# A shorter coefficient chain ahead of the second norm, quantised tiles moved behind the mixes, and split waits of the score pairs

### Which function is being tuned?

```python
x = x + attn(xn) + ffn(xn)                  # layer 0
xn = layernorm(x)                           # layer 1
# inside the attention of layer 1, x is xn:
xn2 = ln(xn, ln1_g, ln1_b); xp = shift(xn2) # shift by one token
k = (xn2*mix_k + xp*(1-mix_k)) @ Wk
v = (xn2*mix_v + xp*(1-mix_v)) @ Wv
r = sigmoid((xn2*mix_r + xp*(1-mix_r)) @ Wr)
...
# the ternary block of layer 1:
x_int = clip(round(xn / scale), -127, 127)
y = (x_int * scale) @ (ternary_weight - 1).T + bias
```

### Which lines change?

GpSimd computes the factor of the two norms as (var*(1+eps) + eps^2)^(-1/2), releases ScalarE with that factor and its offset after four instructions, and computes the quantiser's coefficients afterwards, behind a semaphore of their own. In the second half the two transposes of the normalised tiles go to two of the four accumulation banks, after the first of the six attention steps at u = 35; the quantised tiles are written at u = 38 and transposed at u = 40 and 42, inside the projections. The input of the r projection moves to another buffer, its first half is mixed with the first half of the others, and the projections wait for the second half of their own input. In chunks after the first, each score matmul now waits for the exponential of its own half, where one wait for both stood ahead of the pair.

```diff
-    xk, xv, xr, rwT = [H[:, 4096 * i:4096 * (i + 1)] for i in range(4)]
+    xk, xv, _, rwT = [H[:, 4096 * i:4096 * (i + 1)] for i in range(4)]
+    xr = xnT
...
 # TensorE, step()
-                if G and cc:
-                    e.wait_ge(s_exp, 2 * G)
                 for a in range(2):
-                    if G and not cc:
+                    if G:
                         e.wait_ge(s_exp, 2 * G - 1 + a)
...
 # TensorE, l1_tr()
             if k < 2:
                 e.wait_ge(s_xh, 4 * c + 2 * p + 2)
+                if p:
+                    ps = take_bank(("xh", c, 1, k))[:].bitcast(BF16)
+                    for b in range(8):
+                        t = 4 * k + b // 2
+                        i = e.matmul(ps[:, b * 128:(b + 1) * 128], tokA[b % 2][:, t * 128:t * 128 + 128],
+                                     idb[:], is_transpose=True, start=True, stop=True)
+                    done["xh", c, 1, k] = mark(i)
+                    return
...
 # TensorE, after()
+            now = sched(c, u)
             if u == 35:
-                for k in range(4):
+                for s in now[:1]:
+                    step(c + 1, s)
+                now = now[1:]
+                for k in range(2):
                     l1_tr(c, 1, k)
+            if u in (40, 42):
+                l1_tr(c, 1, 2 + (u - 40) // 2)
...
 # TensorE, k/v/r projections
-                    e.wait_ge(s_mix, 6 * c + (3, 4, 6)[m])
+                    e.wait_ge(s_mix, 6 * c + 4 + m)
...
 # VectorE, mixes()
             mix(p, xk, CMK)
             mix(p, xv, CMV)
-            if p:
-                mix(0, xr, CMR)
-                mix(1, xr, CMR)
+            mix(p, xr, CMR)
...
 # VectorE, after()
-            if u == 34:
+            if u == 35:
+                for k in range(2):
+                    l1_evac(c, 1, k)
+                mixes(c, 1)
+            if u == 38:
                 xq2(c, 1, 0)
                 xq2(c, 1, 1)
-            if u == 35:
-                for k in range(4):
-                    l1_evac(c, 1, k)
-                mixes(c, 1)
+            if u in (40, 42):
+                l1_evac(c, 1, 2 + (u - 40) // 2)
...
 # GpSimd, l1_chain()
-            rsqrt(a, var, 2)
-            own(e.tensor_tensor(b, var, a, ALU.mult))
-            own(e.tensor_tensor(b, b, a, ALU.mult))
-            rsqrt(f, b, 2)
-            own(e.tensor_tensor(f, f, a, ALU.mult))
+            own(e.tensor_scalar(f, var, 1.0 + EPS, EPS * EPS, ALU.mult, ALU.add))
+            own(e.tensor_tensor(f, f, cst[:, K_NH:K_NH + 2], ALU.pow))
             o = pl[:, 54 + 2 * p:56 + 2 * p]
             own(e.tensor_tensor(o, mean, f, ALU.mult))
-            own(e.tensor_scalar(o, o, -1.0, None, ALU.mult))
+            e.tensor_scalar(o, o, -1.0, None, ALU.mult).then_inc(s_l1c, 1)
+            rsqrt(a, var, 2)
             own(e.tensor_scalar(g, a, wcol[:, C_SI:C_SI + 1], None, ALU.mult))
             o = pl[:, 62 + 2 * p:64 + 2 * p]
             own(e.tensor_tensor(o, mean, g, ALU.mult))
+            e.tensor_scalar(o, o, -1.0, MAGIC, ALU.mult, ALU.add).then_inc(s_l1d, 1)
             own(e.tensor_tensor(b, mean, a, ALU.mult))
             own(e.tensor_scalar(b, b, -1.0, None, ALU.mult))
-            e.tensor_scalar(o, o, -1.0, MAGIC, ALU.mult, ALU.add).then_inc(s_l1c, 1)
```

More of the change, by code:

```diff
@@ L145, in build_nc @@
     s_pq, s_pst = sem("s_pq"), [sem("s_pst0"), sem("s_pst1")]
+    s_l1d = sem("s_l1d")
     s_mm, s_t, s_S, s_av = sem("s_mm"), sem("s_t"), sem("s_S"), sem("s_av")
@@ L394, in after @@
                     y_tr(c, 1, k)
-            for s in sched(c, u):
+            for s in now:
                 step(c + 1, s)
@@ L689, in yh @@
                 e.wait_ge(s_yc, 2 * c + p + 1)
-                e.wait_ge(s_t, tdone["yh", c, 0, 1] if p else tdone["xh", c, 1, 1])
+                if p:
+                    e.wait_ge(s_t, tdone["yh", c, 0, 1])
+                else:
+                    e.wait_ge(s_mm, done["xh", c, 1, 1])
             e.activation(out=tokA[i][:], in_=x1[:, t * D:(t + 1) * D], func=AF.Identity,
@@ L988, in xq2 @@
             if i == 0:
-                e.wait_ge(s_l1c, 2 * c + p + 1)
+                e.wait_ge(s_l1d, 2 * c + p + 1)
             if p:
@@ L1002, in ln_evac @@
         def ln_evac(key, k, p, dst, cg, cb):
-            t_wait(key)
+            if key in done:
+                d = d_wait(key)
+                src, sem_ = Dps[d][:].bitcast(BF16), s_bank[d]
+            else:
+                t_wait(key)
+                src, sem_ = TB[0], s_tev
             for b in range(4):
@@ L1006, in ln_evac @@
                 i = e.tensor_scalar(dst[:, kb, 2 + 256 * p:2 + 256 * p + 256],
-                                    TB[0][:, b * 256:(b + 1) * 256], cols[:, cg + kb:cg + kb + 1],
+                                    src[:, b * 256:(b + 1) * 256], cols[:, cg + kb:cg + kb + 1],
                                     cols[:, cb + kb:cb + kb + 1], ALU.mult, ALU.add)
-            i.then_inc(s_tev, 1)
+            i.then_inc(sem_, 1)
         def l1_evac(c, p, k):
@@ L1031, in mixes @@
                 first_col(c, xln, xcar)
-            e.wait_ge(s_tev, tdone["xh", c, p, 1])
+                e.wait_ge(s_tev, tdone["xh", c, 0, 1])
+            else:
+                k = bank["xh", c, 1, 1]
+                e.wait_ge(s_bank[k % 4], k // 4 + 1)
             join()
```

### Where does the old version spend its time?

How to read it: one execution, slowest core, us unless ns; L and a number is a source line. 1 busy time by engine, 2 the same in 40 slices (tenths; PEclk the granted TensorE clock), 3 DMA queues, 4 the chain that set the end, 5 groups by cost and what they waited for, 6 DMA issues and landing times.

```text
span 4658.5 us, 69617 instructions; the slowest of 8 cores (4635.8 to 4658.5 us)
## 1 busy us (share of the span) xinstructions
PE 4054.2 (87%) x22588; PEld 1683.4 (36%) x22588; DVE 1956.4 (42%) x3073; ACT 2433.1 (52%) x5843; POOL 691.3 (15%) x1060
## 2 busy tenths in 40 slices
PE   4785956899889998899899998899888998899788
PEld 2112522335333353334333353334433353334333
DVE  4553433325542445325552345325452345423552
ACT  3773435744577436645467446654467445673031
POOL 2000201200230012101220021201211012200130
PEclk8557978999899998999899998999999998999899
DMA  6668968764323552254422653245522643235535
GB/s 178 216 195 188 207 137 145 150 223 158 132 88 126 208 186 101 86 200 167 155 96 97 221 177 109 87 167 193 179 92 77 227 167 123 91 137 191 179 122 190
DMA packets 98446, 718.03 MB, mean 154 GB/s; under 512 B 11672, under 2 KB 11720, under 8 KB 22064
## 3 DMA queue, kind: packets, MB, share of 16 engines
q1 hardware_dynamic: 82128, 617.04, 38.0%
q0 software_dynamic: 15968, 96.56, 9.9%
HBM read 715.59 MB, written 69.26 MB: 168 GB/s over the span
## 4 chain that ended last, share of the span: by engine, by line
PE 76%; DVE 7%; DMA 6%; ACT 5%; issue 4%; POOL 1%; another core or an unknown queue 1%; DVEq 0%; ACTq 0%; POOLq 0%; SPq 0%
PE ps L424 10%; PE ps L569 10%; PE ps L551 10%; PE ps L467 9%; PE ps L251 7%; PE ps L265 7%; PE ps L505 7%; PE ps L235 3%; PE ps L522 3%; PE ps L297 3%; PE ps L442 2%; DMA ring<-wb 2%; ACT E L639 2%; DMA wb<-tmp 2%; PE ps L428 2%
## 5 line engine op out<-in xcount | busy, mean ns | idle before, releaser
L639 ACT ACTIVATE E<-ps,mcols 128x512 bf16<-128x512 f32 x2048 | 1385.5, 682 | 728.8 <-PE ps L251 728.7
L251 PE MATMUL ps<-qpk 64*128 64x512 bf16 x2048 | 505.4, 426 | 124.2 <-ACT E L639 119.9
L467 PE MATMUL ps<-ring,H 128*128 128x512 bf16 x2048 | 493.7, 387 | 40.2 <-DMA ring<-wb 40.2
L265 PE MATMUL ps<-E,V 128*64 128x512 bf16 x2048 | 462.1, 448 | 50.9 <-DVE raw L842 50.5
L551 PE MATMUL ps<-H,ring 128*128 128x512 bf16 x2048 | 489.0, 385 | 0.6 <-DMA ring<-wb 0.6
L424 PE MATMUL ps<-ring,xqT 128*128 128x512 bf16 x2048 | 488.1, 381 | 0.9 <-DVE rsT L963 0.9
L569 PE MATMUL ps<-ring,H 128*128 128x512 bf16 x2048 | 467.7, 380 | 0.0
L639 ACT ACTIVATION_READ_ACCUMULATOR E<-ps,mcols 128x1 f32 x2048 | 407.6, 199 | 0.0
L505 PE MATMUL ps<-H,ring 128*128 128x512 bf16 x1536 | 379.6, 394 | 18.9 <-DVE H L1051 8.8
L1333 DVE TENSOR_TENSOR H<-tmp 128x512 bf16<-128x512 f32 x256 | 177.1, 692 | 450.1 <-ACT tmp L807 450.1
L251 PEld LDWEIGHTS ps<-qpk 64*128 64x128 bf16 x2048 | 114.8, 94 | 593.2 <-issue 587.4
(11 more groups left out here) (200 smaller groups left out, 4573.1 us busy)
## 6 DMA issues: line engine op xcount, KB each, us to landing
ring<-wb SPq DMA_DIRECT2D x542, 1024.0 KB, 5.2
wb<-wc POOLq DMA_DIRECT2D x32, 1024.0 KB, 24.9
H<-wl SPq DMA_DIRECT2D x13, 2048.0 KB, 13.9
wb<-tmp POOLq DMA_DIRECT2D x18, 1024.0 KB, 14.3
out<-xA POOLq DMA_DIRECT2D x32, 512.0 KB, 6.7
xA<-x POOLq DMA_DIRECT2D x28, 512.0 KB, 7.1
x<-wl SPq DMA_DIRECT2D x5, 2048.0 KB, 14.5
xA<-wl SPq DMA_DIRECT2D x4, 2048.0 KB, 12.5
```

The source lines that it names most:

```text
L251: e.matmul(Sps[a][:], qv[64 * a:64 * a + 64, pr, kb, :], qv[64 * a:64 * a + 64, pr, 4 * qr:4 * qr + 4, :], start=True, stop=True).then_inc ...
L265: i = e.matmul(Aps[64 * a:64 * a + 64, :], vv[:, pr, kb, 64 * a:64 * a + 64], E[:, es + 512 * a:es + 512 * a + 512], start=(kb == 0), stop ...
L467: ins = e.matmul(pss[b][:], hqT[p][:, fb * 256 + i * 128:fb * 256 + i * 128 + 128], ring[w % RING][:, (fb % 4) * 1024 + hf * 512: (fb % 4) ...
L639: e.activation(out=E[:, es + 512 * a:es + 512 * a + 512], in_=Sps[a][:], func=AF.Exp, scale=1.0 / 32.0, bias=mcols[:, 2 * pr + a:2 * pr + ...
```

### How fast was the old version?

| What | Value |
|---|---|
| median of three timed runs | 4764.35 us |
| lowest and highest timed run | 4671.14 and 4827.53 us |
| time of the profiled execution | 4660.14 us |
| span in its trace (slowest core) | 4658.5 us |
| TensorE matmul busy | 4054.2 us (87%) |
| ScalarE busy | 2433.1 us (52%) |
| VectorE busy | 1956.4 us (42%) |
| GpSimd busy | 691.3 us (15%) |
| TensorE's share of the chain that ended last | 76% |

### Faster or slower?

Run time went down by 1.2%.

The kernel takes 4615.91 us in the median after the change, where the kernel before takes 4665.46 to 4671.14 us. Its ratio to the kernel before is 0.9883, with a 95% interval of 0.986 to 0.9906: 1.2% faster, some 55 us. The forecast was 4580 us (4520 to 4690). Some runs of every kernel here had one die at a lower clock and were up to 13% longer, among them the 4764.35 us given above as the median of the kernel before; all comparisons leave them out. The profiled executions took 4660.14 us before and 4615.91 us after.

What follows compares the result with a forecast made beforehand. TensorE, 87% busy, was taken to bound the kernel. Gains of 84, 12 and 20 us, 116 us in all, less about 30 us, were to bring the profiled 4660.14 us to 4580 us, between 4520 and 4690 us.

Steps and rivals of the forecast that it cites:

- 84 and 20 us less 30: Seven chunks gain 84 us, further burst steps 20 us; about 30 us come off for satisfied waits and VectorE's moved work.
- The stretch itself: From the first half's last ternary matmul to the first k projection, 24.4 us: projections begin 13 us earlier.
- The step that failed: Per chunk: projections 13 us earlier, less 1.2 us for two later transposes; 12 us in each of seven chunks, 84 us.
- The 30 us that the prediction took off: Taken off the 116 us of gains, for satisfied waits between score matmuls and VectorE's work moved into the projections.
- Split waits: Seven further burst steps per chunk gain 0.4 us each, 20 us in all; in the stretch, steps take 1.7 us.
- The strongest way to the other side: Wait inside every score pair stops its two matmuls overlapping: 0.2 us on some 800 steps, 160 us, time about 4710 us.
- The short chain: GpSimd's coefficient chain releases ScalarE after four instructions, about 2 us instead of 5.9 us, before the ternary product ends.
- The last chunk: It has no attention steps and gains about as much as the others from the earlier mixes, 12 us.

### Why the direction was right and the gain smaller

The main cause of the measured 55 us: the stretch between the first half's ternary product and the first k projection shrank as forecast, from 25.0 to 10.3 us in a usual chunk, and 11 us of these 14.7 were given back in other stages, most of it because TensorE ran into work that stands behind VectorE's mixes, the operations that write the inputs of the k, v and r projections. Two such things were found: VectorE's copy of finished attention sums out of PSUM, without which TensorE may not start the next sums, and ScalarE's first exponential of k. With the copy alone put ahead of the mixes the kernel took 4528.12 us and not 4615.91 us, and with that exponential freed of the mixes as well 4516.65 us (on another chip, so that the times alone do not tell these two apart). The k/v/r stage, which the change had lengthened from 61.7 to 67.9 us, went to 66.0 and 63.2 us with them; its old length and the two moved transposes make 62.6 us. (The gain in time is larger than what had been given back: 6.6 us a chunk of it, in W2's second half, the kernel before lost too.)

That the time fell within the stated range is owed to the width of the range: for the first seven chunks the sum had 84 and 20 us less 30, so 74 us, and they gained 30 us (8.2 in the first, 3.6 in each of the six others).

- **The stretch itself.** The prediction had the first k projection start 13 us earlier; it started 14.7 us earlier. Of these, 11.6 us are waits (TensorE idle for 13.9 us before, 2.3 us after) and 3.1 us its own work there: two transposes moved away, and the rest runs faster, since the stretch has 1.3 us at half the clock where it had 20.2 us. The mechanisms acted as described: normalised tiles ready in time, two transposes in 1.07 us without exchange, and the mixes began 6.2 us after the ternary product (1770.64 and 1764.41), where it had been 14.1 us (1251.98 and 1237.85). The two moved transposes cost 0.45 us each in the projections (blocks of 2.94 us where others take 2.49 us), 0.9 us against 1.2 us forecast.
- **The step that failed: "13 us less; the two later transposes give back 1.2 us: 12 us in each of seven chunks".** It took the start of the first projection for the end of the stage. The last mix moved by 11.0 us only, from 27.5 to 16.4 us after the last weight load of that ternary product, and behind it wait the copy, for which the next value matmuls stood 3.50 us, and the k exponential, which holds up the next attention step's exponentials. After the first wait the next eight matmuls ran at half the clock, 3.60 us where 1.90 us is usual. The k/v/r stage grew by 6.2 us, of which the transposes explain 0.9. The 30 us that the prediction took off for met waits and for VectorE's work in the projections, 4 us a chunk, were 11 us a chunk for all that was given back.
- **A term that was missing.** The mixes of r's first half were moved to where the first half is mixed, and the prediction gave that place no price. There the copy already waited behind 16 mixes; behind 24 TensorE's wait grew from 4.20 to 7.37 us, and W2's second half from 48.5 to 51.4 us. With that half of r mixed late again W2's second half took 47.7 us, k/v/r 3.0 us more, and the kernel 4618.14 us, the same.
- **Split waits.** The prediction gave them (each score matmul waits for the exponential of its own half) 20 us in the bursts outside the stretch and part of the 12 us in it. For the 20 us no run shows a gain: the stages with those bursts (second ternary product, Wo and Wfr) went from 83.5 to 82.5 us a chunk, but with the single wait put back alone they took 81.6 us. In the stretch the split brings TensorE 2.8 us earlier to a wait. With the single wait put back alone the kernel took 4580.83 us, 35 us less, and a chunk 5.3 us less. 2.5 of these are the stretch and k/v/r together: the wait for the copy fell from 3.50 to 0.41 us and the half-clock time in k/v/r from 8.9 to 2.6 us a chunk. The rest lies in the stages with the bursts, the attention output and Wfk, and its cause is open.
- **The strongest way to the other side came only in part.** A wait inside a score pair was feared to part its two matmuls by 0.2 us on 800 steps, 160 us. It parted them by 0.62 us on 105 of 896 pairs, those where the second exponential was not done; on the others, where the wait is already met, a block of eight matmuls and its step take 2.49 us in both kernels. The feared 160 us did not come.
- **The short chain.** With GpSimd's old coefficient chain put back alone the kernel took 4638.96 us, 23 us more: the stretch was 4.6 us longer, but a usual chunk 1.7 us. With the quantised tiles alone put back ahead of the mixes it took 4600.96 us in one run, 15 us less, though the stretch was 5.1 us longer. Two parts that shorten the stretch by 5 us each are thus worth less than 2 us a chunk or nothing while the projections run into the mixes.
- **The last chunk** was forecast at 12 us and gained 15.3 us: 10.3 us in the stretch, and 4.9 us in W2's second half, where the first half's tiles now come in time.

In W2's second half VectorE's copy had its data at 1728.11 and ran at 1736.79, behind mixes that have nothing to do with it. The Trainium skill, page "TensorE: Matmul & The Clock Gate", opening table, says that ScalarE, VectorE and GpSimd take their queues strictly in order; the trace agrees, with 8.7 us between ready and run.

What stays open: in most chunks the attention-output and query stage and the Wfk stage (a channel-mixing product) each grew by 1.5 us, 3 us a chunk and some 20 us in all. In both, blocks ran at half the clock for 3.3 to 3.4 us longer than before. In the first, TensorE's waits are the same before and after; why the clock then falls in one kernel and not in the other was not settled.

### What carries over to other kernels?

When a wait is shortened, follow every engine past the point where the waiting engine starts again: what counts is when the last thing behind the moved work is through, here a copy and an exponential that stood in program order behind mixes they did not need. A long run of off-path work on an engine that also frees a buffer of the critical engine belongs behind that release, even when it is itself not urgent. Undo the parts of a compound change one at a time: of the four undone here one carried a gain (the short chain), one was neutral (the place of r's first half), and two, each of which shortened the visible stretch, made the kernel slower beside the others (the split waits, and by a single run the place of the tiles).

### What did the runs show of the hardware that was not expected?

Already satisfied waits between the two matmuls of a score pair on TensorE cost nothing that the trace shows (0.32 us for the pair, 2.49 us for block and step, with and without). The two matmuls of a pair (64 rows each) run side by side when both are free: they start some 3 ns apart and take 0.39 us together, where one alone takes 0.37 us. So a pair that a wait parts counts as more busy time of TensorE without more work.

The clock can fall behind a short wait, and behind the same wait need not. In the attention-output stage TensorE waits 2.1 us for the same eviction in both kernels. The windows around it, each with its length, the busy time and count of five engines, the granted clock (third from the end), the DMA share and GB/s, before:

```profile
1638.00:1640.00 2.00, 0.46 (x8) 0.29 (x6) 2.00 (x4) 1.24 (x1) 0.25 (x1) 1.00 0.77 307
1640.00:1642.00 2.00, 1.48 (x14) 0.82 (x16) 1.65 (x4) 0.00 (x0) 0.00 (x0) 1.00 0.86 180
1642.00:1645.00 3.00, 3.00 (x33) 1.41 (x30) 1.48 (x3) 1.24 (x1) 0.00 (x0) 1.00 1.00 407
```

and after:

```profile
1627.00:1629.00 2.00, 0.26 (x5) 0.09 (x2) 2.00 (x5) 1.24 (x1) 0.00 (x0) 1.00 0.54 133
1629.00:1631.00 2.00, 1.68 (x10) 0.89 (x12) 1.46 (x4) 0.00 (x0) 0.00 (x0) 0.63 0.90 223
1631.00:1634.00 3.00, 3.00 (x24) 1.23 (x21) 0.48 (x1) 0.49 (x1) 0.00 (x0) 0.68 0.85 355
```

The clock stays at 2.4 GHz before and falls to 1.2 GHz for part of two windows after; 3.4 us at half the clock make the stage 1.5 us longer. From the first W1 product to the last matmul the cores spent 448 us at half the clock before and 394 us after, in a mean of eight.
